# A graph attention layer on one core: half of the start's token chunks and three quarters of the first mask moved into the first unit

### What is the reference?

```python
h = jnp.maximum(_layernorm(x, axis=-1), 0.0)
allowed = (adj > 0) | (jnp.swapaxes(adj, 1, 2) > 0) | eye
q, k, v = jnp.split(h @ Wqkv.T + bqkv, 3, axis=-1)           # then split into heads
scores = jnp.einsum('bhqd,bhkd->bhqk', q * scale, k)
scores = jnp.where(allowed[:, None], scores, -jnp.inf)
ctx = jnp.einsum('bhqk,bhkd->bhqd', softmax(scores, axis=-1), v)
t = _layernorm(h + ctx @ Wo.T + bo, ln1_g, ln1_b)
ff = jax.nn.relu(t @ W1.T + b1) @ W2.T + b2
out = x + _layernorm(t + ff, ln2_g, ln2_b)
```

### Which lines change?

A second set of tables (PE_FIRST and so on) places the side pieces of unit 0; the old tables serve all others. In a tag such as "K0.2" or "M3.0" the number behind the dot is the chunk or the unit whose mask it is. The start now holds chunks 0 and 1, the statistics of chunk 2, and mask pieces 0 and 1 of unit 0, with lists of its own for each engine. Unit 0 carries mask pieces 2 to 7 of its own mask, chunks 2, 3 and 4, and the mask of unit 1. Every chunk now uses one set of buffers for its Q and K (in `mlp` and `ctxT`, K of chunk 4 in `z`) where chunks 0 to 3 used two sets in turn; the first four chunks keep their tokens in `xh`, `y`, `z` and `x_res`. The attention of unit 0 waits for mask pieces one by one, and its weighted values for V by chunk; the order of first loads is new, and w1 and w2 are loaded at step 14.

```diff
-START_PIECES = ("T0", "T1", "Q0", "Q1", "K0", "K1", "V0", "V1", "N", "Ma", "Mb")
+
+
+PE_FIRST = {"T0.2": (0, 2), "T1.2": (0, 2), "N.1": (0, 2), "K0a.2": (1, 0), "K0b.2": (1, 1), "K1a.2": (1, 1),
+            "M2.0": (1, 2), "K1b.2": (2, 0), "V0a.2": (3, 0), "V0b.2": (3, 0), "M3.0": (4, 0), "V1a.2": (4, 1),
...
+ACT_FIRST = {"T0.2": (0, 0), "x_eps.3": (1, 0), "T1.2": (1, 0), "K0.2": (1, 1), "sign2.0": (1, 1), "h01.3": (2, 0),
+             "h23.3": (2, 0), "K1.2": (2, 1), "high_K.2": (3, 0), "sign3.0": (3, 1), "V0.2": (3, 1), "V1.2": (4, 0),
+             "sign4.0": (4, 1), "sq_K.2": (4, 1), "T0.3": (5, 0), "T1.3": (5, 1), "sign5.0": (6, 0), "K0.3": (6, 1),
+             "K1.3": (8, 0), "high_K.3": (8, 0), "V0.3": (8, 0), "sign6.0": (8, 0), "x_eps.4": (9, 0),
...
+             "T1": (15, 1), "sq_Q.3": (16, 1), "sign2": (17, 0), "copy0": (17, 1), "Q0": (18, 0), "sign3": (19, 0),
...
+
+DVE_FIRST = {"N.1": (0, 0), "xs01.3": (0, 1), "xs23.3": (1, 0), "x_agg.3": (1, 0), "M2.0": (1, 1), "M3.0": (4, 0),
...
+             "M5": (26, 0), "M6": (27, 0), "xs23": (27, 1), "x_agg": (28, 1), "M7": (28, 1), "N": (31, 1)}
+
...
+              "quad5": (11, 2), "diag5": (12, 0), "low_K": (12, 2), "diag6": (13, 1), "quad6": (13, 2),
+              "x_pow": (14, 0), "diag7": (15, 1)}
...
+SP_FIRST = {"cols3.0": 0, "rows3.0": 0, "cols4.0": 0, "K.2": 0, "rows4.0": 3, "cols5.0": 3, "k.2": 6, "hres.2": 6,
+            "x.4": 7, "rows5.0": 7, "cols6.0": 7, "K.3": 9, "rows6.0": 9, "cols7.0": 9, "k.3": 10, "rows7.0": 11,
+            "cols0.1": 11, "rows0": 11, "Q.2": 11, "cols1": 11, "hres.3": 11, "Q.3": 12, "rows1": 12, "cols2": 13,
+            "w": 14, "rows2": 14, "cols3": 14, "hres": 15, "q0": 16, "x": 16, "rows3": 18, "cols4": 18, "rows4": 18,
+            "cols5": 18, "y": 18, "Q": 18, "cols6": 21, "rows5": 22, "v": 22, "cols7": 22, "rows6": 22, "rows7": 22,
+            "V": 23, "cols0": 28, "K": 28}
+
+
+PE_START = ("M0.0", "T0.0", "T1.0", "K0.0", "K1.0", "Q0.0", "Q1.0", "V0.0", "V1.0", "bo", "T0.1", "T1.1", "K0.1", "K1.1",
+            "M1.0", "Q0.1", "Q1.1", "N.0", "V0.1", "V1.1")
+ACT_START = ("sign0.0", "x_eps.0", "h01.0", "h23.0", "bias", "T0.0", "T1.0", "x_eps.1", "K0.0", "K1.0", "high_K.0", "h01.1",
+             "Q0.0", "Q1.0", "high_Q.0", "h23.1", "V0.0", "V1.0", "sq_K.0", "T0.1", "T1.1", "sign1.0", "K0.1", "K1.1", "high_K.1",
+             "sq_Q.0", "Q0.1", "Q1.1", "high_Q.1", "x_eps.2", "V0.1", "V1.1", "h01.2", "h23.2", "sq_K.1", "sq_Q.1")
+DVE_START = ("xs01.0", "xs23.0", "x_agg.0", "M0.0", "xs01.1", "xs23.1", "x_agg.1", "consts", "bo", "M1.0", "xs01.2", "xs23.2",
+             "x_agg.2", "N.0")
+POOL_START = ("x_pow.0", "diag0.0", "x_pow.1", "low_K.0", "low_Q.0", "diag1.0", "res.0", "low_K.1", "x_pow.2", "low_Q.1", "res.1")
 
...
 PE_STEPS, ACT_STEPS, DVE_STEPS, POOL_STEPS, SP_STEPS = (
-    by_place(t) for t in (PE_AT, ACT_AT, DVE_AT, POOL_AT, SP_AT))
+    (by_place(first), by_place(table)) for first, table in (
+        (PE_FIRST, PE_AT), (ACT_FIRST, ACT_AT), (DVE_FIRST, DVE_AT), (POOL_FIRST, POOL_AT), (SP_FIRST, SP_AT)))
+
+
+def of(tag, standard):
+
+    name, dot, number = tag.partition(".")
+    return name, int(number) if dot else standard
 
...
+    def at(self, steps, place):
+
+        return steps[min(self.n, 1)].get(place, [])
...
+        z_flat = z[:].rearrange("p j d -> p (j d)")
+
         class Prep:
 
 
             def __init__(self, c):
-                if c < TJ:
-                    half = c % 2
-                    self.h = probs_flat[:, c * TJ * D:(c + 1) * TJ * D].rearrange("p (j d) -> p j d", d=D)
-                    ht = probs_flat[:, (4 + half) * 2 * T:(5 + half) * 2 * T]
-                    qk32 = [mlp_flat[:, (4 * half + 2 * o) * T:(4 * half + 2 * o + 2) * T] for o in range(2)]
-                    parts = [[pairs_flat[:, (4 * half + 2 * o + part) * T:(4 * half + 2 * o + part + 1) * T]
-                              for part in range(2)] for o in range(2)]
-                    self.v = v_sb[:, c * TJ:(c + 1) * TJ, :]
-                else:
-                    self.h = xh[:]
-                    ht = mlp_flat[:, 6 * T:8 * T]
-                    qk32 = [mlp_flat[:, (2 + 2 * o) * T:(4 + 2 * o) * T] for o in range(2)]
-                    parts = [[mlp_flat[:, part * T:(part + 1) * T] for part in range(2)],
-                             [ctxT_flat[:, part * T:(part + 1) * T] for part in range(2)]]
-                    self.v = v_stage[:]
+                self.h = (xh[:], y[:], z[:], x_res)[c] if c < TJ else xh[:]
+                k_place = z_flat if c == TJ else ctxT_flat
+                parts = [[mlp_flat[:, part * T:(part + 1) * T] for part in range(2)],
+                         [k_place[:, part * T:(part + 1) * T] for part in range(2)]]
+                ht = v_stage[:].rearrange("p j d -> p (j d)") if c == TJ - 1 else mlp_flat[:, 6 * T:8 * T]
                 self.hT = ht.rearrange("p (k t) -> p k t", t=T)
-                self.qk32 = [a.rearrange("p (g t) -> p g t", t=T) for a in qk32]
+                self.qk32 = [mlp_flat[:, (2 + 2 * o) * T:(4 + 2 * o) * T].rearrange("p (g t) -> p g t", t=T)
+                             for o in range(2)]
                 self.high, self.low = ([parts[o][part].bitcast(F16).rearrange("p (g t) -> p g t", t=T)
                                         for o in range(2)] for part in range(2))
+                self.v = v_sb[:, c * TJ:(c + 1) * TJ, :] if c < TJ else v_stage[:]
...
                 sp.dma_start(qk_bias[:], bqkv[0:2 * D].rearrange("(c p) -> p c", p=P)).then_inc(qkv_loaded, 16)
             sp.dma_start(wqkv_sb[:], wqkvT.rearrange("(k p) n -> p k n", p=P)).then_inc(qkv_loaded, 16)
             load_cols(0, 0)
             load_rows(0, 0)
+            load_x(1)
             for dst, src in (
                 (wo_sb[:], woT.rearrange("(k p) n -> p k n", p=P)),
                 (v_bias[:], bqkv[2 * D:3 * D].rearrange("(c p) -> p c", p=P)),
@@ -542,68 +605,77 @@
...
             ):
                 with nc.allow_non_contiguous_dma(reason="small vectors, once"):
                     sp.dma_start(dst, src).then_inc(weights_loaded, 16)
-            load_x(TJ)
-            for c in range(TJ):
-                if c:
-                    load_cols(0, 2 * c)
-                    load_rows(0, 2 * c)
-                store_qk(c, 0)
-                load_cols(0, 2 * c + 1)
-                if c == 0:
-                    for g in range(G):
-                        load_q(0, g)
-                store_qk(c, 1)
-                load_rows(0, 2 * c + 1)
-                store_residual(c)
-                load_k_chunk(c)
-            load_cols(1, 0)
+            load_cols(0, 1)
+            load_x(2)
+            load_rows(0, 1)
+            store_qk(0, 1)
+            store_qk(0, 0)
+            load_k_chunk(0)
+            for g in range(G):
+                load_q(0, g)
...
+            load_cols(0, 2)
+            store_residual(0)
+            load_rows(0, 2)
+            sp.wait_ge(b2_summed, 1)
+            sp.wait_ge(bo_summed, 1)
+            load_x(3)
+            store_qk(1, 1)
+            load_k_chunk(1)
+            store_qk(1, 0)
+            store_residual(1)
 
             for u in units:
                 n = u.n
                 b, q = divmod(n, QT)
                 for i in range(STEPS):
...
@@ -750,11 +821,11 @@
                 pe.wait_ge(masked, 2 * s + 2)
                 if kt == 0:
                     wait(pe, ctx_copied, n * G + g)
-                    if n == 0 and g == 0:
-                        for half in range(2):
-                            prep_bank(TJ - 1, f"V{half}").wait_drained(pe)
                     if n >= QT and n % QT == 0:
                         pe.wait_ge(v_loaded[g], 16 * (n // QT))
+                if n == 0 and g == 0 and kt % TJ == 0:
+                    for half in range(2):
+                        prep_bank(kt // TJ, f"V{half}").wait_drained(pe)
                 for j in range(HG):
                     h = HG * g + j
...
+            for tag in ACT_START:
+                name, c = of(tag, None)
+                if name[:4] == "sign":
+                    sign(c, int(name[4]))
+                elif tag == "bias":
+                    act.wait_ge(qkv_loaded, 16 * N_QKV)
+                    act.mul(qk_bias[:], qk_bias[:], QK_SCALE).then_inc(bias_scaled, 1)
+                    act.wait_ge(bias_scaled, 1)
+                else:
+                    prep(c, name)
...
-                    if i == 0:
+                    if n == 0 and i < KT and i % PK == 0:
+                        dve.wait_ge(mask_made, i // PK + 1)
+                    elif n and i == 0:
                         dve.wait_ge(mask_made, (n + 1) * PIECES)
-                        if n == 0:
-                            for c in range(TJ):
-                                wait_h_stored(dve, c)
```

More of the change, by code:

```diff
@@ L159, in take_bank, with bank_key @@
         uses[index] += 1
-    for c in range(TJ):
-        for tag in START_PIECES:
```

(78 more changed lines are left out.)

140 lines of the change are left out of this document (65 added, 75 removed), and 19 rows, old and new, of tables (ACT_FIRST, DVE_FIRST, PE_FIRST, POOL_FIRST).

### Where does the old version spend its time?

How to read it: one execution, slowest core, us unless ns; L and a number is a source line. 1 busy time by engine, 2 the same in 40 slices (tenths; PEclk the granted TensorE clock), 3 DMA queues, 4 the chain that set the end, 5 groups by cost and what they waited for, 6 DMA issues and landing times.

```text
span 4188.6 us, 60703 instructions
## 1 busy us (share of the span) xinstructions
PE 4007.5 (96%) x23172; PEld 1647.4 (39%) x23172; DVE 3172.0 (76%) x3572; ACT 2958.5 (71%) x3650; POOL 3432.2 (82%) x1737
## 2 busy tenths in 40 slices
PE   5789999999999999999999999999999999999996
PEld 2324443444443344443344444344444444333333
DVE  1578778877778777778777878777877877877773
ACT  3677777777777777777777777777777777666662
POOL 2578888888888888888888888888888888888784
PEclk7899999999999999999999999999999999999998
DMA  6733455433544435344453335543355443523300
GB/s 192 221 108 97 124 152 161 121 114 105 160 145 124 125 120 162 109 128 126 141 164 108 111 116 157 161 126 111 96 161 146 131 121 107 160 88 95 91 21 16
DMA packets 441926, 525.93 MB, mean 126 GB/s; under 512 B 22304, under 2 KB 352032, under 8 KB 441632
## 3 DMA queue, kind: packets, MB, share of 16 engines
q1 hardware_dynamic: 441632, 522.02, 42.4%
HBM read 404.50 MB, written 117.44 MB: 125 GB/s over the span
## 4 chain that ended last, share of the span: by engine, by line
PE 80%; DVE 8%; ACT 4%; issue 4%; POOL 3%; DMA 1%; SPq 0%; DVEq 0%; POOLq 0%; ACTq 0%
PE slot L729 20%; PE ctx_ps L760 19%; PE bank L791 11%; PE den_ps L743 9%; PE bank L800 9%; DVE probs L1131 5%; PE bank L696 4%; PE bank L774 3%; PE bank L676 2%; ACT slot L1037 2%; PE bank L704 2%; POOL pairs L1429 1%; DVE ctxT L1155 1%; POOL pairs L1436 1%; DMA adj_rows<-in_adj 1%
## 5 line engine op out<-in xcount | busy, mean ns | idle before, releaser
L1131 DVE TENSOR_TENSOR probs<-slot,mask 128x1024 f32<-128x1024 f32 x2048 | 2467.9, 1219 | 746.7 <-ACT slot L1037 675.3
L1429 POOL TENSOR_TENSOR pairs<-probs 128x1024 f32<-128x1024 f32 x1024 | 2399.1, 2364 | 539.6 <-DVE probs L1131 422.8
L1037 ACT ACTIVATE slot<-slot 128x1024 f32<-128x1024 f32 x2048 | 2060.4, 1011 | 1071.3 <-PE slot L729 1067.5
L729 PE MATMUL slot<-q_stack,k_stack 128*128 128x512 f16 x4096 | 1220.9, 383 | 69.1 <-DVE probs L1131 59.1
L760 PE MATMUL ctx_ps<-probs,v_sb 128*32 128x512 f32 x8192 | 1081.8, 600 | 0.0
L729 PEld LDWEIGHTS slot<-q_stack,k_stack 128*128 128x128 f16 x4096 | 305.3, 98 | 1184.1 <-DVE probs L1131 690.7
L791 PE MATMUL bank<-yT,w_sb 128*128 128x512 f32 x1024 | 518.7, 601 | 1.0 <-ACT yT L982 1.0
L800 PE MATMUL bank<-w_sb,mlp 128*128 128x256 f32 x2048 | 517.8, 384 | 0.0
L743 PE MATMUL den_ps<-pairs,ones 128*32 128x512 f32 x3584 | 471.6, 604 | 3.9 <-POOL pairs L1429 3.9
L800 PEld LDWEIGHTS bank<-w_sb,mlp 128*128 128x128 f32 x2048 | 382.3, 190 | 154.5 <-issue 53.3
L760 PEld LDWEIGHTS ctx_ps<-probs,v_sb 128*32 128x32 f32 x8192 | 204.4, 109 | 519.1 <-issue 487.7
(11 more groups left out here) (95 smaller groups left out, 2381.2 us busy)
## 6 DMA issues: line engine op xcount, KB each, us to landing
adj_cols<-in_adj SPq DMA_DIRECT2D x256, 512.0 KB, 3.9
adj_rows<-in_adj SPq DMA_DIRECT2D x256, 512.0 KB, 4.5
qk_dram<-mlp SPq DMA_DIRECT2D x64, 512.0 KB, 4.3
q_stack<-qk_dram SPq DMA_DIRECT2D x256, 128.0 KB, 5.4
k_stack<-qk_dram SPq DMA_DIRECT2D x56, 512.0 KB, 7.5
y<-h_dram SPq DMA_DIRECT2D x32, 512.0 KB, 4.5
yT<-in_x SPq DMA_DIRECT2D x32, 512.0 KB, 5.5
out<-z SPq DMA_DIRECT2D x32, 512.0 KB, 4.9
```

Of the source, the lines that this page charges most:

```text
L729: mm = pe.matmul(slots[half][:, e, :], k_stack[:, h, kt * P:(kt + 1) * P], q_stack[:, h, :], start=True, stop=True)
L1037: act.activation(slots[half][:], slots[half][:], ACT.Exp, scale=EXP_SCALE) \
L1131: dve.tensor_tensor(probs[:, s % PR, 2 * half:2 * half + 2, :], slots[half][:], mask[:, at:at + 1, :].to_broadcast([P, 2, T]), ALU.mult).t ...
L1429: gp.tensor_tensor(pairs[:, m % 2, heads], probs[:, a, heads], probs[:, a + 1, heads], ALU.add) \
```

### What were the times without the change?

| | value |
|---|---|
| timed runs, median (lowest to highest) | 4189.04 us (4187.29 to 4191.7) |
| profiled execution: its own time, its span | 4190.34 us, 4188.6 us |
| PE matmul busy | 4007.5 us (96%) |
| POOL busy | 3432.2 us (82%) |
| DVE busy | 3172.0 us (76%) |
| ACT busy | 2958.5 us (71%) |
| first score matmul of unit 0 | 133.8 us |

### What did the forecast say?

It took only the first 261.7 us to change, with no engine full there and the start a chain of loads, small steps and mask pieces. The sum was 4189 - 67 + 15 + 5 = 4142 us, range 4118 to 4166.

### Did it help?

New time over old: 0.993, so faster.

The kernel took 4162.09 us (median of four runs, 4159.89 to 4162.38) against 4190.01 us for the kernel before (median of four runs, 4187.29 to 4191.7; the 4189.04 us of the table ahead is the median of three of them). The ratio is 0.993, with a 95% interval of 0.9914 to 0.9946. The profiled execution has a span of 4158.1 us, 30.5 us less than the 4188.6 us of before.

What follows compares the result with a forecast made beforehand.

Steps and rivals of the forecast that it cites:

- The start: Before the first score: half of the start's 133.7 us goes, first score near 67 us, which removes 67 us.
- the step that failed: In unit 0: moved work nearly fits, deadlines stop attention now and then; 143 us, 15 more than before.
- 136 us of TensorE and 114 of ACT: Unit 0's work: TensorE about 103 + 33 us by stretched rows, ACT 85 + 29 us against 38 us idle.
- Near 120 us at full clock: In unit 0: TensorE's 136 us by stretched rows would be near 120 us at full clock.
- Late loads: In unit 0: 5 us more for loads that come late, since DMA is already at 0.54 there.
- The strongest way to the other side: Chunk 3's side pieces hold unit 0 up at each deadline: 200 us or more, total 4197; slower by over 0.2%: 0.02.

### Why the prediction held as a whole, and where its steps missed

The forecast was 4142 us, with 4118 to 4166 as the range and faster at 0.95. The kernel took 4162.09 us instead of 4190.01, so the direction was right and the time fell in the upper end of the range. That it fell inside is in part luck. From the first score on, the start lost 85.5 us where 67 were forecast, and unit 0 gained 59.6 us where 15 + 5 were: one term was 18.5 us too small, the other 39.6, and nearly half of the second miss was cancelled by the first.

The times below go by other marks. Unit 0 runs from its first exponential on ScalarE (the first exp) to that of unit 1, and has 32 steps of attention.

**The main cause of the outcome.** The start lost 81.9 us (first exp at 53.0 instead of 134.9 us), because the attention of unit 0 no longer waits for two chunks and six mask pieces; unit 0 gave 56.1 us of them back (177.0 instead of 120.9 us). With all of that work put back and the old order in unit 0, new buffers and start order kept, the first exp came at 137.6 us, unit 0 took 113.7 us and the kernel 4182.75 us, ratio 0.9983 to before (interval 0.9974 to 0.9993). So the new buffers and the new order of loads give some 6 us of the gain of 28, for which the prediction had no term, and the move itself gives the other 21: 84.6 us less in the start against 63.3 us more in unit 0.

**The start: right mechanism, too small a size.** The prediction took half of the start's 133.7 us, 67 us, since half of the chunks go. The mask pieces were mis-sized in that: six of eight go, not half, and they stood in a row. With the six alone put back at the start's end the first exp came 39.4 us later, 6.6 us for each; with chunks 2 and 3 alone put back it came 36.0 us later, 18.0 us for each.

**What the mask pieces and the chunks bring.** The six mask pieces are the cheap part: put back, they shortened unit 0 by 8.9 us only and lost the whole gain (4192.48 us, ratio 1.0004). The two chunks are nearly neutral: put back, they shortened unit 0 by 32.9 us and the kernel took 4164.81 us, against 4162.09 with the change, the intervals overlapping. The prediction did not part the two.

**Unit 0: the step that failed.** The prediction had the moved work nearly fit into idle time and gave unit 0 15 us more, and 5 us for late loads. It grew by 56.1 us. The amounts of work were right: 136 us of TensorE and 114 of ACT were forecast, and from 48.2 to 235.8 us they were 137.5 and 116.2 us. (In the forecast's ACT sum, half of the start's 55.4 us is 28 us and not 29.) But TensorE, busy 33.6 us more by the marks of the exps (96.1 to 129.7 us), was also idle 22.5 us more (24.8 to 47.3 us). The reading that idle time is room was the error. Three things were seen in its place:

- Every side piece has a place in the order of four engines. TensorE's projections stand ahead of the next scores, ACT's copy ahead of the next exp, VectorE's mask piece behind two masked halves. In the trace sixteen V matmuls waited 4.2 us for VectorE's mask piece, ran 5.4 us, and VectorE then idled 7.0 us. Over unit 0 TensorE's waits for mask pieces rose from 3.0 to 19.5 us and those for ACT's copies and signs from 0.2 to 11.5, while those for masked scores fell from 20.8 to 14.4: together 21.4 of the 22.5 us of added idle time. With the same work and the places of some pieces changed in steps 0 to 15, those steps took 92.5 us instead of 99.3, and the kernel 4156.36 us.
- A mask piece holds one of two shared banks until VectorE reads it, and TensorE stands behind it. Two kernels that differ in that hold, in fourteen small transposes and in TensorE's wait for the signs took 184.8 and 166.2 us for unit 0, 18.6 us apart, of which 12.6 us lay in its second half.
- The second half of unit 0 got its own load, which the prediction left out: the new table puts the projections of chunk 4 in steps 17 to 28, where the old one had them in steps 1 to 11, and packs the mask of unit 1 into steps 14 to 28 instead of 2 to 31. The half rose from 56.6 to 77.7 us, with 14.7 us more of TensorE busy (42.5 to 57.2). Put back alone, neither the mask pieces (77.8 us) nor the chunks (77.3 us) changed that; with the old tables it was 54.8 us.

**"Near 120 us at full clock" was not granted.** The prediction let TensorE's 136 us shrink by clock. It was busy for 137.5 us from 48.2 to 235.8 us, at a mean granted clock of 0.91.

**Late loads.** 5 us were set aside for them. The trace has no wait of TensorE for a load in unit 0, and GpSimd's longest for adj was 3.2 us; the adj loads left the chain. The 13.5 us load that stood on the chain of unit 0 before is gone as well: with all work put back but the new start order kept, VectorE's wait of 5.1 us for it was gone and unit 0 was 7.2 us shorter than before.

**The strongest way to the other side did not come.** It had K of chunk 3 hold up unit 0 at each deadline, for 200 us or more in unit 0. (Its sum adds 75 us; 200 us are 72 more than the 128 of before.) TensorE's waits show none for K, though unit 0, at 187.6 us from the first score, came nearer to that than to the 148 forecast.

**What stays open.** Steps 0 to 15 took 99.3 us with the change and 58.9 us with all put back. By what was moved, these 40 us are accounted for: the six mask pieces put back alone took 9.0 us off them, the two chunks 32.5 us. By what makes them cost that, they are not. The hold of the bank has 6.0 us and the order that was tried 6.8, which may overlap; the rest was not parted, nor was the part of the lower clock (0.89 instead of 0.98). Neither TensorE's nor ACT's amount of work alone sets these steps: with half of the projections left out (half of 27.3 us of TensorE's time by the profile) they fell by 2.0 us, and with about 6 us more of ACT they rose by 4.2. The amounts of VectorE, GpSimd and the DMA queues, and the one set of buffers that chunks 2, 3 and 4 share, were not changed by themselves.

### What carries over to other kernels?

A start that fills its buffers piece by piece is worth shortening, and the pieces that wait for a load and three engines in turn are the first to move: six mask pieces took 39.4 us there and 8.9 us as side pieces, while two chunks took 36.0 and 32.9. Idle time inside a loop whose engines wait for each other need not be room: here 33.6 us more of TensorE's work brought 22.5 us more of idle time. Ask of each moved piece which engine stands behind it and which shared buffer it holds, and until whose turn. When two large terms of opposite sign make the result, forecast and measure each by itself, with marks that every variant has, such as the first exp of each unit.

### What did the runs show of the hardware that was not expected?

- Less work for TensorE went with a lower clock and came back as slower matmuls. In steps 0 to 15 of unit 0, leaving out half of the projections (of 27.3 us) lowered TensorE's busy time by 7.0 us only, as the mean granted clock fell from 0.89 to 0.84, a mix of stretches at 2.4 and at 1.2 GHz. It was 0.85 with the mask transposes left out, 0.86 with the six mask pieces put back in the start and 0.88 with the two chunks put back. The Trainium skill, in TensorE: Matmul & The Clock Gate, What's actually happening, says that the clock is set by how busy the array has been of late. By that rule a TensorE that waits more is granted less, and this trace agrees in part: 1.00 in unit 1, where it was busy for 119.8 of 120.3 us, and 0.91 in unit 0, at 137.5 of 187.6, but 1.00 also in the start, at 29.3 of 48.2.
- VectorE's mask instruction, 128 x 1024, took 1209 ns with one input from PSUM in BF16 and one from SBUF in int32 (the kernel with the change), and 1802 and 1743 ns in the two kernels with the same int32 tile from SBUF as both inputs.
